# Counting the steps of an alignment path from a transposed copy of small numbers

### What does this kernel compute?

```python
def _align_one(small, large):                     # 1024 x 512 each
    D = _pairwise_euclidean(small, large)
    R = _dtw_cost(D)          # r = d + min(up, left, diagonal), cell by cell
    i_idx, j_idx, valid = _backtrack(R, T_small, T_large)
    contrib = small[i_idx] * valid[:, None].astype(small.dtype)
    return jnp.zeros((T_large, d)).at[j_idx].add(contrib)

x = x + vmap(_align_one)(ctx_1024, layernorm(x))
x = x + ffn(layernorm(x), W_r, W_k, W_v, mu_r, mu_k)
```

### Which lines change?

ScalarE now copies the byte that the scan wrote, read as an unsigned integer, into an fp16 buffer of its own (two halves) in which the 64 rows of one column lie side by side. TensorE first adds a constant (0 and 36) and then 32 times the same column to both counts, which a scale of 1/120 and two roundings tell apart. The ring row is written at its own index instead of one above; VectorE waits, before the first step of a block, for ScalarE's copy of the block two before it, and no longer for TensorE.

```diff
-INSIDE = 2.0**15
+INSIDE, BESIDE = 120, 36
...
-        both = part(reg_b, 22720, 2 * pitch, "p (q t w) -> p q t w", FP16, q=2, t=RING)
-        left = both[:, 1]
+        ring_bytes = part(reg_b, 22720, pitch, "p (t w z) -> p t w z", U8, t=RING, w=W + 2)[:, :, :, 1]
+        hist = part(reg_b, 22720 + pitch, W * TB, "p (a w t) -> p a w t", FP16, a=2, w=W)
+        beside = part(reg_b, 22720 + pitch + W * TB, TB, "p (q t) -> p q t", FP16, q=2)
...
-                if k % 2:
-                    act.activation(left[:, at:at + n, 1:W + 1], ring[:, at - 1:at - 1 + n, 1:W + 1], ACT.Sign)\
-                       .then_inc(left_ready, 1)
-                else:
-                    act.activation(left[:, 0:1, 1:W + 1], ring[:, RING - 1:RING, 1:W + 1], ACT.Sign)
-                    act.activation(left[:, 1:n, 1:W + 1], ring[:, 0:n - 1, 1:W + 1], ACT.Sign).then_inc(left_ready, 1)
+                act.activation(hist[:, k % 2, :, 0:n].rearrange("p w t -> p t w"), ring_bytes[:, at:at + n, 1:W + 1],
+                               ACT.Copy).then_inc(hist_ready, 1)
                 act.wait_ge(cnt_in_psum, i + 1)
...
-                act.activation(cmid[:, 0:n], ps[k % 2][:, 0:n], ACT.Identity, bias=magic[:, 0:1], scale=1.0 / INSIDE)\
-                   .then_inc(cnt_taken, 1)
+                act.activation(cmid[:, :, 0:n], ps[k % 2][:, 0:2 * n].rearrange("p (q t) -> p q t", q=2), ACT.Identity,
+                               bias=magic[:, 0:1], scale=1.0 / INSIDE).then_inc(cnt_taken, 1)
...
-                act.activation(cnt[:, k % 2, 1, 0:n], ps[k % 2][:, n:2 * n], ACT.Copy).then_inc(cnt_rounded, 1)
                 act.wait_ge(cnt_taken, i + 1)
-                act.activation(cnt[:, k % 2, 0, 0:n], cmid[:, 0:n], ACT.Identity, bias=magic[:, 1:2])\
-                   .then_inc(cnt_rounded, 1)
+                act.activation(cnt[:, k % 2, :, 0:n], cmid[:, :, 0:n], ACT.Identity, bias=magic[:, 1:2])\
+                    .then_inc(cnt_rounded, 1)
...
-                pe.wait_ge(left_ready, i + 1)
+                pe.wait_ge(hist_ready, i + 1)
...
+                sums = ps[k % 2][:, 0:2 * n].rearrange("p (q t) -> p q t", q=2)
+                pe.matmul(sums, identb[:, :], beside[:, :, 0:n], start=True, stop=False)
                 for j in range(W):
-                    last = pe.matmul(ps[k % 2][:, 0:2 * n].rearrange("p (q t) -> p q t", q=2), identb[:, :],
-                                     both[:, :, at:at + n, 1 + j], start=(j == 0), stop=(j == W - 1))
+                    last = pe.matmul(sums, identb[:, :], hist[:, k % 2, j, 0:n].unsqueeze(1).broadcast_to([P, 2, n]),
+                                     start=False, stop=(j == W - 1))
                 last.then_inc(cnt_in_psum, 1)
-                pe.wait_ge(cnt_in_psum, i + 1)
-                pe.sem_inc(ring_free, 1)
...
-                if t % TB == 3 and k < NBLK - 1:
-
-                    dve.wait_ge(ring_free, NBLK - 1 - k)
-                dve.tensor_tensor_scan(ring_out[:, (t - 1) % RING, 1:W + 2], choice[:, t % RING, :],
-                                       ring[:, t % RING, 1:W + 2], ring[:, t % RING, 0:1],
+                if t % TB == TB - 1 and k < NBLK - 2:
+
+                    dve.wait_ge(hist_ready, NBLK - 2 - k)
+                dve.tensor_tensor_scan(ring_out[:, t % RING, 1:W + 2], choice[:, t % RING, :],
+                                       ring[:, (t + 1) % RING, 1:W + 2], ring[:, (t + 1) % RING, 0:1],
                                        ALU.max, ALU.mult).then_inc(dve_step, 1)
```

### What did one profiled run look like?

One profiled execution on the slowest core, in us unless ns is written; L12 is line 12 of the kernel. 1 busy time (PEld: TensorE's weight loads), 2 busy tenths in 40 slices (PEclk: granted clock), 3 DMA queues, 4 the chain that ended last, 5 costly groups with the idle time before them and its releaser, 6 DMA issues.

```text
span 1487.8 us, 21239 instructions
## 1 busy us (share of the span) xinstructions
PE 1085.4 (73%) x4573; PEld 705.7 (47%) x4590; DVE 1273.2 (86%) x9613; ACT 598.6 (40%) x926; POOL 181.9 (12%) x191
## 2 busy tenths in 40 slices
PE   6879999846634434430223799899899899999998
PEld 4663343312211113330112456455465688888887
DVE  6689999999999999999999979779582688687673
ACT  4334544334233332210011455544562355555553
POOL 4000000000000000000000011001001234443342
PEclk9888999987867666565555778878878999999999
DMA  8337654546569887463201177477467001010001
GB/s 304 41 44 131 149 131 93 114 72 122 77 159 219 233 226 158 72 179 114 77 20 32 39 178 165 98 175 177 91 149 163 1 29 58 29 58 29 22 22 43
DMA packets 199105, 159.67 MB, mean 107 GB/s; under 512 B 149152, under 2 KB 154272, under 8 KB 195904
## 3 DMA queue, kind: packets, MB, share of 16 engines
q1 hardware_dynamic: 171728, 73.61, 24.0%
q0 software_dynamic: 8048, 42.49, 12.4%
q10 hardware_dynamic: 19200, 42.21, 8.5%
HBM read 80.84 MB, written 52.28 MB: 89 GB/s over the span
## 4 chain that ended last, share of the span: by engine, by line
DVE 51%; PE 33%; ACT 10%; issue 4%; DMA 1%; SPq 0%; POOL 0%; ACTq 0%; POOLq 0%; DVEq 0%
DVE rrow L1130 18%; PE ps L1006 16%; DVE rrow L1126 10%; PE ps L963 6%; DVE reg_b L1134 4%; DVE reg_b L1138 4%; DVE reg_b L1167 4%; DVE mrow L1123 4%; PE ps L951 4%; DVE reg_b L1171 3%; PE ps L988 2%; ACT slot L711 2%; ACT work L707 2%; ACT work L709 2%; PE ps L829 1%
## 5 line engine op out<-in xcount | busy, mean ns | idle before, releaser
L1167 DVE TENSOR_TENSOR_SCAN reg_b<-reg_b 128x33 fp8e4<-128x33 bf16 x1120 | 324.8, 290 | 55.8 <-PEq L967 53.7
L1130 DVE TENSOR_TENSOR_SCAN rrow<-mrow,rrow,reg_b 128x33 f32<-128x33 f32 x1120 | 320.2, 286 | 0.0
L872 PE MATMUL ps<-reg_a,reg_b 128*128 128x512 f32 x448 | 214.2, 622 | 17.1 <-ACT reg_b L613 16.3
L963 PE MATMUL ps<-reg_b,identb 128*128 128x128 f16 (+1 forms) x576 | 129.8, 399 | 130.9 <-ACT reg_b L727 82.8
L1123 DVE TENSOR_TENSOR mrow<-rrow 128x32 f32<-128x32 f32 x1120 | 216.1, 193 | 0.6
L1171 DVE STREAM_SHUFFLE reg_b<-reg_b 128x1 bf16<-128x1 bf16 x1120 | 169.6, 151 | 0.1
L1126 DVE STREAM_SHUFFLE rrow<-rrow 128x1 f32<-128x1 f32 x1120 | 169.4, 151 | 0.2 <-issue 0.2
L963 PEld LDWEIGHTS ps<-reg_b,identb 128*128 128x128 f16 x576 | 67.8, 120 | 192.0 <-issue 51.1
L872 PEld LDWEIGHTS ps<-reg_a,reg_b 128*128 128x128 f32 x448 | 83.8, 197 | 113.8 <-issue 97.9
L626 ACT ACTIVATE reg_b<-reg_b,magic 128x2048 bf16<-128x2048 f16 (+1 forms) x18 | 35.2, 1958 | 216.1 <-DVEq L1122 201.3
L951 PE MATMUL ps<-slot 128*128 128x512 f32 x384 | 112.3, 460 | 12.3 <-ACT slot L711 9.6
(11 more groups left out here) (158 smaller groups left out, 2155.7 us busy)
## 6 DMA issues: line engine op xcount, KB each, us to landing
reg_b<-in_ctx SPq DMA_DIRECT2D x16, 1024.0 KB, 8.8
d_scratch<-reg_b ACTq DMA_DIRECT2D x64, 256.0 KB, 4.7
part_scratch<-halves ACTq DMA_DIRECT2D x32, 512.0 KB, 5.8
slot<-part_scratch POOLq DMA_DIRECT2D x16, 1024.0 KB, 10.0
reg_b<-d_scratch SPq DMA_DIRECT2D x56, 256.0 KB, 7.6
reg_a<-etmp POOLq DMA_DIRECT2D x12, 1024.0 KB, 7.1
reg_a<-reg_b POOLq DMA_DIRECT2D x12, 1024.0 KB, 8.0
choice_scratch<-reg_b ACTq DMA_DIRECT2D x16, 528.0 KB, 5.5
```

Source lines behind the costliest of these rows:

```text
L872: pe.matmul(ps[q % 4][:, :], ctxT[n % 2][:, k, P * b:P * b + P], xnT[:, k, N * b + C * h:N * b + C * h + C], start=(k == 0), stop=False)
L963: last = pe.matmul(ps[k % 2][:, 0:2 * n].rearrange("p (q t) -> p q t", q=2), identb[:, :], both[:, :, at:at + n, 1 + j], start=(j == 0), s ...
L1130: dve.tensor_tensor_scan(rrow[:, r, 1:W + 2], mrow[:, r, :], dring[:, k % 2, t % TB, :], rrow[:, r, 0:1], ALU.min, ALU.add).then_inc(dve_s ...
L1167: dve.tensor_tensor_scan(ring_out[:, (t - 1) % RING, 1:W + 2], choice[:, t % RING, :], ring[:, t % RING, 1:W + 2], ring[:, t % RING, 0:1], ...
```

### What were the times without the change?

| | |
|---|---|
| median of three runs | 1491.64 us (1489.8 to 1492.48) |
| the profiled execution: time, span | 1489.5 us, 1487.8 us |
| busy: PE, DVE, ACT, POOL | 1085.4 (73%), 1273.2 (86%), 598.6 (40%), 181.9 us (12%) |
| count matmuls L963 | x576, 129.8 us busy |
| backward scan L1167, shuffle L1171 | x1120 each, 324.8 and 169.6 us busy |
| granted TensorE clock, 700 to 820 us, 850 to 1150 us | 0.50; 0.73 to 0.88 by windows of 30 us |

### What did the forecast say?

The prediction took the ScalarE-TensorE loop of copy, counts, rounding and expansion as the bound from the first stage block; 13 blocks saving 3.8 to 5.4 us each, cut for VectorE's pace, took off 53 us: 1439 us, range 1424 to 1463.

### Faster or slower?

The edit cost 2.1% of the run time.

The changed kernel took 1522.86 us (median of 4 runs, 1518.29 to 1524.37) against 1490.76 us for the kernel before (median of 4 runs on the same chip): a ratio of 1.0209, 95% interval 1.0185 to 1.0233, so 2.1% slower. The span of the profiled execution grew from 1487.8 to 1521.0 us.

The account below looks back on a forecast made before the run.

Parts of the forecast that it names:

- What bounds the stretch: From the first stage block, the ScalarE-TensorE loop, 22.9 us in an ordinary block, outlasts VectorE's 21.0 us per block.
- The copy keeps its 1.8 us: ScalarE's copy of a block, now written column by column, should still take 1.8 us.
- the strongest way to a slower kernel: Scattered two-byte stores stretch ScalarE's copy to four times 1.8 us, costing 5.4 us in each of 13 blocks: about 1516 us.
- The counts: TensorE's count matmuls on contiguous columns run at the weight load's pace, 70 to 118 ns, saving 3.5 to 5.1 us per block.
- The rest of the loop: One evacuation fewer, and one copy instead of two in even blocks, save perhaps 0.3 us more.
- The sum: Thirteen blocks at 3.8 to 5.4 us save 49 to 70 us, upper end cut for VectorE's pace; 53 us taken.
- The release: Freeing the ring with ScalarE's copy only removes VectorE's waits, 53.7 us in nine, that the loop had caused.
- The rivals: Other causes for the slow copy, named after the traces: byte type or spacing, stores colliding at 128 bytes, ScalarE's ring release.

### Why was the prediction wrong?

The forecast was 1439 us, faster; the kernel took 1522.86 us against 1490.76 before. The main cause is one term: ScalarE's copy. Written column by column it takes 9.32 us a block and not the 1.8 to 1.9 us of the copy before, because each two-byte value is stored 128 bytes behind the last one. With only the order of the walk turned (reads 68 bytes apart, stores side by side) it took 3.83 us and the kernel 1455.96 us; with the same bytes stored in rows it took 1.91 us.

- **What bounds the stretch.** The forecast took the loop of copy, counts, rounding and expansion as the bound from the first stage block on, and counted 13 turns of it. In the changed kernel this held: the chain that ended last holds 13 copies and 13 counts. With half of the columns copied (4.77 us) the kernel took 1468.84 us, and with the walk turned (3.83 us) 1455.96 us: 11.9 and 12.2 us less for each us that the copy was shorter. With a copy as long as the forecast had it (1.91 us; reads and stores both contiguous, the counts then add the wrong rows) the kernel took 1426.12 us, 13 us below the forecast and inside its range of 1424 to 1463. But there the loop is not the bound of 13 turns: VectorE's 1120 steps, 366 us without a wait (the forecast had 367), fill the chain until 988 us, and only five counts stand on it. The forecast had allowed for VectorE's pace only by a cut at the upper end of its saving. In these three kernels the loop also gave something back: writing the counts to DRAM took 6.1 to 7.6 us on the chain of the later stage blocks, 1.65 us in the changed kernel.
- **The copy keeps its 1.8 us.** This is the step that failed. The forecast took the duration from a copy of nearly as many values with rows on both sides. The change turned one side, and the row did not cover that. The term just before it explained slow matmuls by operands 68 bytes apart, and the forecast priced the copy as if ScalarE's stores were free of this. The case was named as the strongest way to a slower kernel, at four times the old copy and 1516 us; all outcomes slower than before together had a chance of 0.04. It came at five times.
- **The counts.** 3.5 to 5.1 us a block were to be saved, from an estimated 70 to 118 ns a matmul, whose lower end stands in no row; 3.73 were. That the spacing of the columns set the pace is borne out: with the buffer in rows, 64 bytes apart, the counts went back to 6.95 us a block. That the weight load would set the pace of contiguous columns is not: at a granted clock of 0.50, 32 matmuls of 64 columns took 1.9 us and 32 of 128 columns 3.6 us, each with a weight load of the same size, so the columns did. The lower end of the saving was met for another reason: after a 9.2 us copy, with 0.78 us of work for TensorE in 9.50 us, the counts ran at a granted clock of 0.51, 107 ns each; after a 1.8 us copy, with 0.79 us of work in 2.10, at 1.00, 56 ns each. In such a block the long copy so cost about 1.6 us beyond its own length.
- **The rest of the loop.** 0.3 us were to be saved by one evacuation and one copy fewer; the part from the counts to the next copy became 1.41 us shorter in an ordinary block. The largest piece is the first four expansion matmuls, 2.06 us before and 1.00 after; another is a pause of 0.29 us between counts and expansion (1103.27 to 1103.56 us), gone with TensorE's own wait for its counts. The evacuation saved is not among them: in an ordinary block the chain goes from the counts to the expansion and holds no rounding, and in a stage block the rounding took 0.70 us before (0.31, 0.11 and 0.28) and 0.79 after (0.38 and 0.41).
- **The sum.** In an ordinary block +7.42 from the copy, -3.73 from the counts, -1.41 from the rest: +2.28 us. Over the stretch: 9.5 us later at the first stage block's counts (2.0 of them from before the backward recurrence), 27.4 us more to the last counts, 3.8 us less in them, 33.1 us of the 33.2 by which the spans differ.
- **The release.** The forecast gave it no gain of its own, only waits that the loop causes. The waits grew from 53.7 to 76.5 us with the longer loop, and fell to nothing once the copy was 1.9 us. With the copy stored in rows and counts of 6.95 us the kernel took 1481.26 us, 0.65% less than before, so moving the release to ScalarE cost no more than the change's other small savings gave back.

The rivals fell. The byte type was in every variant, at 1.91 us where both sides were rows. Columns 132 bytes apart left the copy at 9.24 us, so it is not a collision at just 128 bytes. Half of the columns, scattered in the same way, took 4.77 us: the price is per value.

The Trainium skill's page "Advanced Engine Details and Errata", section "Memory Cachelines", says that SBUF has 16-byte lines and that accesses which each fall on a different line are penalised. The copies here agree in kind: 0.93 ns a value with rows on both sides, 1.87 with reads 68 bytes apart, 4.55 with stores 128 bytes apart. No run has a distance between 2 and 64 bytes, so the 16 bytes are not tested here, nor is a reason why stores should cost more than reads.

### What carries over to other kernels?

A duration from the profile covers an access pattern, not a number of elements: when a change transposes data inside a copy, one side becomes spaced, and that side has to be priced before the rest of the sum is believed. Where a transposition must be made, try it with the spacing on the reads and the stores side by side; here this turned a loss of 2.1% into a gain of 2.2%, with the order of one access pattern. And price the term by the number of times it stands on the path, and ask which engine takes over when it shrinks: here one microsecond of copy was worth some 12 us of the kernel, down to the length at which VectorE's own pace became the bound.

### What did the runs show of the hardware?

- ScalarE's copy was far slower with spaced stores than with spaced reads: 2048 values a partition took 9.32 us with stores 128 bytes apart, 3.83 us with reads 68 bytes apart, 1.91 us with neither. The two distances differ, and no run has reads and stores spaced alike.
- TensorE's moving operand, two-byte columns 68 bytes apart, cost 232 ns for 128 columns (1.81 ns each) both in the stretch with a granted clock of 0.50 and later at 0.73 to 0.88; 64 bytes apart it was 217 ns. Contiguous columns followed the granted clock, 107 and 56 ns.
- The write of the counts to DRAM (64 KB), which the chain waits for in stage blocks, took 6.53 us at the last stage block of the kernel whose copy took 1.91 us and 6.75 us where it took 3.83, but 1.64 us in the changed kernel. In the first two it was issued 6.1 us after the last 1024 KB transfer of the unit before, in the changed kernel 13.1 us after. It probably meets that transfer; this was not tried.
